# Moving key preparation, buffers, gates, table and first loads at the seams between four stages of one kernel

## The diff under test

It does five things. The keys and values of layer 2 (`K`) are made in stretch one, near its end, instead of ahead of stretch two. The last turn of a loop writes `tile_y` and `dest` to places of its own and each of its three tiles to its own bank of PSUM, and is scattered tile by tile; the counter `y_free` is gone, and VectorE waits on the stores themselves. In stretch two `T` stands ahead of `R`, and the sum of the two choices is formed in `logits3`. The table takes fewer dependent steps, and VectorE releases it before the experts' numbers are written. The first four tiles are loaded by two queues, SyncE's and ScalarE's, two each. The words of both lists are also in a new order, the `C` words are gone, and the last batch's outputs are added and stored in two parts.

```diff
 ORDER_A = words(
...
-    "Y13 R10 L01 Y23 Z03 Z22 Z13 L11 Z32 R20 Z23 L02 L21 L31 L12 Z33 L22 L03 R01 L32 L13 L23 R11 R02 L33 R21 R03 R12 "
-    "R13 R22 R23 ")
...
+    "Y13 L01 R10 Y23 Z03 Z22 Z13 L11 Z32 R20 Z23 L02 L12 L21 K0 L31 Z33 L22 L03 K1 R01 L32 L13 K2 L23 R02 R11 L33 "
+    "R21 R03 R12 R13 K3 R22 R23 ")
 ORDER_C = words(
-    "K0 K1 K2 K3 D00 D01 D10 D02 F0 Q00 D11 Q10 D12 H00 H10 Q01 Q02 Q11 M00 D03 C10 H01 M10 D13 C10 O00 Q12 H11 H02 "
-    "O10 H12 F1 G0 M01 E00 M02 E10 C10 E20 E30 B00 M11 M12 O01 B10 O02 W0 S00 O11 G1 S10 O12 Q03 E01 Q13 E11 C50 S20 "
-    "G2 E21 S30 H03 E31 A00 B01 H13 A10 A20 B11 M03 C00 W1 E02 E12 S01 A30 E22 J00 M13 S11 O03 S21 J10 E32 B02 L00 "
-    "O13 S31 G3 L10 A01 E03 A11 E13 A21 A31 B12 E23 W2 J01 S02 E33 B03 S12 B13 C20 S22 W3 S32 S03 S13 S23 J11 L01 "
-    "A02 A12 C00 R0 A22 T0 S33 A32 L11 A03 A13 J02 A23 R1 J12 T1 A33 L02 L12 J03 C40 C40 R2 T2 J13 L03 L13 R3 T3 ")
+    "D00 D01 D10 D02 F0 Q00 Q10 D11 D12 H00 H10 Q01 Q02 Q11 M00 D03 H01 M10 O00 D13 Q12 H11 H02 H12 O10 F1 G0 M01 "
+    "M02 E00 E10 E20 E30 M11 M12 B00 O01 O02 B10 W0 S00 O11 G1 S10 O12 E01 Q03 G2 Q13 E11 S20 E21 S30 H03 E31 A00 "
+    "B01 H13 A10 A20 B11 M03 E02 W1 E12 S01 A30 E22 J00 M13 S11 S21 O03 J10 S31 O13 E32 L00 A01 B02 L10 G3 E03 A11 "
+    "E13 A21 A31 B12 E23 W2 T0 J01 S02 E33 B03 S12 S22 B13 W3 S32 S03 S13 S23 J11 L01 R0 A02 A12 A22 S33 A32 L11 A03 "
+    "A13 J02 A23 T1 R1 A33 J12 L02 L12 J03 T2 R2 J13 L03 L13 T3 R3 ")
...
     def tile_table(self, tiles):
 
         dve, w, s, c = self.dve, self.w, self.s, self.c
-        n_f, ends, ends2 = w.tiles8[:, 0, :], w.tiles8[:, 1, :], w.tiles8[:, 2, :]
-
-        c.link(dve.tensor_tensor(n_f, w.run[0:1, :], w.small8[0:1, R_BASE, :], ALU.subtract))
-        c.link(dve.tensor_scalar(n_f, n_f, float(P - 1), None, ALU.add))
-        c.link(dve.tensor_copy(w.tiles_i[:, :], n_f))
+        n_f, ends, ends2, skip = (w.tiles8[:, i, :] for i in range(4))
+
+        c.link(dve.tensor_tensor(w.tiles_i[:, :], w.run[0:1, :], w.tile_base[:, :], ALU.subtract))
         c.link(dve.tensor_scalar(w.tiles_i[:, :], w.tiles_i[:, :], P.bit_length() - 1, None, ALU.arith_shift_right))
-        c.link(dve.tensor_copy(ends, w.tiles_i[:, :]))
-
-        a, b = ends, ends2
+        c.link(dve.tensor_copy(n_f, w.tiles_i[:, :]))
+        c.mark(dve.tensor_scalar(skip, n_f, -1.0, float(TILES_E), ALU.mult, ALU.add))
+        a, b, other = n_f, ends, ends2
         for step in (1, 2, 4):
             c.mark(dve.tensor_copy(b[:, 0:step], a[:, 0:step]))
             c.link(dve.tensor_tensor(b[:, step:], a[:, step:], a[:, 0:NE - step], ALU.add))
-            a, b = b, a
+            a, b, other = b, other, b
 
         last = NE - 1
-        no = bcast(w.tile_no[:, 0:tiles], 2, last)
-        end = bcast(a[:, 0:last], 1, tiles)
+        no = w.tile_no[:, 0:tiles]
         free = w.V1[0:1].rearrange("o k g i d -> o (k g i d)")
-        past, starts = (free[:, i * tiles * last:(i + 1) * tiles * last].rearrange("o (n e) -> o n e", e=last) for i in range(2))
-        expert, start = (free[:, (2 * last + i) * tiles:(2 * last + i + 1) * tiles] for i in range(2))
-        c.link(dve.tensor_tensor(past, no, end, ALU.is_ge))
-        c.mark(dve.tensor_reduce(expert, past, AX.X, ALU.add))
-        c.link(dve.tensor_tensor(starts, past, end, ALU.mult))
-        c.link(dve.tensor_reduce(start, starts, AX.X, ALU.max))
-        c.link(dve.tensor_tensor(start, w.tile_no[:, 0:tiles], start, ALU.subtract))
-        c.link(dve.scalar_tensor_tensor(start, expert, float(TILES_E), start, ALU.mult, ALU.add))
-        c.mark(dve.tensor_copy(w.table[:, 0, 0:tiles], expert))
-        c.link(dve.tensor_copy(w.table[:, 1, 0:tiles], start))
-        dve.sem_inc(s.table_ready, 1)
+        past, skipped = (free[:, i * tiles * last:(i + 1) * tiles * last].rearrange("o (n e) -> o n e", e=last) for i in range(2))
+        extra, expert = (free[:, (2 * last + i) * tiles:(2 * last + i + 1) * tiles] for i in range(2))
+        c.link(dve.tensor_tensor(past, bcast(no, 2, last), bcast(a[:, 0:last], 1, tiles), ALU.is_ge))
+        c.link(dve.tensor_tensor(skipped, past, bcast(skip[:, 0:last], 1, tiles), ALU.mult))
+        c.link(dve.tensor_reduce(extra, skipped, AX.X, ALU.add))
+        dve.tensor_tensor(w.table[:, 1, 0:tiles], no, extra, ALU.add).then_inc(s.table_ready, 1)
+        c.link(dve.tensor_reduce(expert, past, AX.X, ALU.add))
+        c.link(dve.tensor_copy(w.table[:, 0, 0:tiles], expert))
...
+PARTS = [(k, 0, NT) for k in range(NB - 1)] + [(NB - 1, 0, NT // 2), (NB - 1, NT // 2, NT)]
+
+
 def add_outputs(dve, w):
 
-    for k in range(NB):
+    for i, (k, a, b) in enumerate(PARTS):
         dve.wait_ge(w.outputs_loaded[k], 16 * 3)
-        dve.tensor_tensor(w.x[:, k], w.x[:, k], tile4(w.prob[:, 2 * k, :]), ALU.add).then_inc(w.first_added, 1)
-        dve.wait_ge(w.first_added, k + 1)
-        dve.tensor_tensor(w.x[:, k], w.x[:, k], tile4(w.prob[:, 2 * k + 1, :]), ALU.add).then_inc(w.result, 1)
+        dve.tensor_tensor(w.x[:, k, a:b], w.x[:, k, a:b], tile4(w.prob[:, 2 * k, :])[:, a:b], ALU.add).then_inc(w.first_added, 1)
+        dve.wait_ge(w.first_added, i + 1)
+        dve.tensor_tensor(w.x[:, k, a:b], w.x[:, k, a:b], tile4(w.prob[:, 2 * k + 1, :])[:, a:b], ALU.add).then_inc(w.result, 1)
...
+    def keys2(k):
+
+        q.open_ta()
+        pe.matmul(w.ta[:, 0:S], sq(w, "k2"), w.cT[:, k, :], start=True, stop=True).then_inc(s.ta_full, 1)
+        q.open_td()
+        pe.matmul(w.td[0:S, 0:P], w.cT[:, k, :], sq(w, "v2"), start=True, stop=True).then_inc(s.td_full, 1)
+        q.pairs(k, w.cx[:, k, :], sc)
...
+    def keys2(k):
+        act.wait_ge(s.keys_ready, NB)
+        a.empty_ta(w.k0T[:, k, :], n=S, bias=col(w, "k2"))
...
+    def keys2(k):
+        d.take_td()
+        d.td_done(dve.tensor_tensor(w.v0[:, k, :], w.td[0:S, 0:P], row(w, "v2")[0:S], ALU.add))
+        dve.sem_inc(sc.v_ready, 1)
+        d.take_pairs(k, sc)
...
-    def keys(k):
-        q.open_ta()
-        pe.matmul(w.ta[:, 0:S], sq(w, "k2"), w.cT[:, k, :], start=True, stop=True).then_inc(s.ta_full, 1)
-        q.open_td()
-        pe.matmul(w.td[0:S, 0:P], w.cT[:, k, :], sq(w, "v2"), start=True, stop=True).then_inc(s.td_full, 1)
-        q.pairs(k, w.cx[:, k, :])
...
+    spread3(0)
+    spread3(1)
...
         c.link(dve.scalar_tensor_tensor(left, w.hot[:, 0, k], REPLACED, lg, ALU.mult, ALU.add))
         d.first_max(left, w.hot[:, 1, k], m2)
         dve.tensor_tensor(e2, m2, m1, ALU.subtract).then_inc(s.route_shifted, 1)
+        dve.tensor_tensor(w.both[:, :, :], w.hot[:, 0, k], w.hot[:, 1, k], ALU.add).then_inc(s.route_ready, 1)
...
     def rows3(k):
-        dve.tensor_tensor(w.both[:, :, :], w.hot[:, 0, k], w.hot[:, 1, k], ALU.add).then_inc(s.route_ready, 1)
         d.positions(k)
...
+def tile_starts(eng, w, first, n):
+
+    return [eng.value_load(w.table[0:1, 1, bass.ds(first + j, 1)], min_val=0, max_val=TILES_ALL - 1) for j in range(n)]
+
+
+def load_tile(eng, w, s, rows, tile, j):
+
+    eng.dma_start(w.tile_rows[:, j, :], rows[bass.ds(tile * P, P), :]).then_inc(s.rows_loaded, 16)
+
+
+def load_first(eng, w, s, rows, half, table_ready, scattered):
+
+    eng.wait_ge(table_ready, 1)
+    tiles = tile_starts(eng, w, half * HALF, HALF)
+    for sem, n in scattered:
+        eng.wait_ge(sem, n)
+    for j, tile in enumerate(tiles):
+        load_tile(eng, w, s, rows, tile, half * HALF + j)
+
+
 def loop_sync(sp, w, s, rows, turns, table_ready, scattered):
 
-    def tiles(first):
-        return [sp.value_load(w.table[0:1, 1, bass.ds(first + j, 1)], min_val=0, max_val=TILES_ALL - 1) for j in range(UNROLL)]
-
-    def load(tile, j):
-        sp.dma_start(w.tile_rows[:, j, :], rows[bass.ds(tile * P, P), :]).then_inc(s.rows_loaded, 16)
-
     def load_turn(first):
-        for j, tile in enumerate(tiles(first)):
-            load(tile, j)
-
-    sp.wait_ge(table_ready, 1)
-    first_tiles = tiles(0)
-    for sem, n in scattered:
-        sp.wait_ge(sem, n)
-    for j, tile in enumerate(first_tiles):
-        load(tile, j)
+        for j, tile in enumerate(tile_starts(sp, w, first, UNROLL)):
+            load_tile(sp, w, s, rows, tile, j)
+
+    load_first(sp, w, s, rows, 0, table_ready, scattered)
...
 def loop_gpsimd(pool, w, s, turns):
 
-    def scatter(it, half, tiles):
-        pool.wait_ge(s.y_out, 2 * it + 3 + half)
-        pool.wait_ge(s.dest_ready, 2 * it + 1 + half)
+    def scatter(it, half, part, tiles, place=0):
+        pool.wait_ge(s.y_out, 2 * it + 3 + part)
+        pool.wait_ge(s.dest_ready, 2 * it + 1 + part)
         pool.sem_inc(s.scatter_open, 1)
         for j in tiles:
-            pool.indirect_dma_start(w.outputs[:, :], bass.IndirectOffsetOnAxis(ap=w.dest[:, j:j + 1], axis=0),
-                                    w.tile_y[:, j, :], None).then_inc(s.y_stored[half], 16)
-
-    pool.sem_inc(s.y_free, 2)
```

(134 more changed lines are left out.)

12 lines of the change are left out of this document (6 added, 6 removed), and 8 rows, old and new, of the table ORDER_A.

## What the kernel has to compute

```python
# layer 0: attention of 16 heads with a mask; all 8 experts computed, the two best mixed per token
# layer 1: attention with a softmax over the queries, two layer norms; one expert (128->512->128, gelu) per token
# layer 2: one head, the 32 largest of the 77 scores kept; the expert is fixed by the position in the sequence
def _read(query, mem_state, top_k, Wq, bq, Wk, bk, Wv, bv, Wo, bo):
    q = query @ Wq.T + bq
    k = mem_state @ Wk.T + bk
    v = mem_state @ Wv.T + bv
    ...
# layer 3: attention of 16 heads without projections of keys; two experts (128->344->128, silu gate) per token
    logits = xt @ Ws + bs
    topk_w, topk_idx = jax.lax.top_k(logits, K)
    topk_w = jax.nn.softmax(topk_w, axis=-1)
    g = jnp.einsum('td,edf->tef', xt, Wg)
    u = jnp.einsum('td,edf->tef', xt, Wu)
    ...
# every part's result is added to x times tanh of its gate
```

## Baseline

| | before |
|---|---|
| median of 3 runs | 833.24 us (830.37 to 833.84) |
| the profiled execution | 833.44 us, span 831.5 us |
| PE busy | 656.8 us (79%) |
| DVE busy | 579.5 us (70%) |
| ACT busy | 291.5 us (35%) |
| POOL busy | 213.7 us (26%) |
| granted clock of PE, mean | 0.88 |

### Its profile

How to read it: one execution, slowest core, us unless ns; L and a number is a source line. 1 busy time by engine, 2 the same in 40 slices (tenths; PEclk the granted TensorE clock), 3 DMA queues, 4 the chain that set the end, 5 groups by cost and what they waited for, 6 DMA issues and landing times.

```text
span 831.5 us, 12376 instructions
## 1 busy us (share of the span) xinstructions
PE 656.8 (79%) x3714; PEld 434.7 (52%) x3714; DVE 579.5 (70%) x1820; ACT 291.5 (35%) x672; POOL 213.7 (26%) x224
## 2 busy tenths in 40 slices
PE   3898878789778898757788865899898972399991
PEld 2555453454343443335688443676775641399990
DVE  4839687957897778786454469389869676277773
ACT  3051321335325265422474343224231421134430
POOL 4121000321030230124144510121201255234441
PEclk9999999999979989975799556999999975599996
DMA  8999997000000000000121100000005000111225
GB/s 274 278 211 176 192 208 110 0 1 1 0 2 0 26 14 0 1 0 30 40 73 39 60 0 1 0 2 1 1 1 212 21 31 32 48 51 51 57 55 164
DMA packets 67992, 51.24 MB, mean 62 GB/s; under 512 B 4960, under 2 KB 65308, under 8 KB 67689
## 3 DMA queue, kind: packets, MB, share of 16 engines
q1 hardware_dynamic: 62313, 42.35, 24.2%
q0 software_dynamic: 3520, 7.27, 2.7%
q10 hardware_dynamic: 2112, 1.05, 0.4%
HBM read 21.04 MB, written 29.61 MB: 61 GB/s over the span
## 4 chain that ended last, share of the span: by engine, by line
PE 44%; DVE 37%; issue 6%; DMA 4%; ACT 3%; SPq 2%; POOL 2%; DVEq 2%; POOLq 0%; ACTq 0%
PE pa L533 5%; PE pa L1047 5%; PE pa L1930 5%; DVE x L701 5%; PE py L548 5%; PE td L583 4%; DVE shifted L741 4%; DVE g L739 4%; PE pa L516 3%; DVE bn_st L637 3%; PE py L1941 3%; PE td L491 2%; DVE nmax L1377 2%; PE py L1058 2%; POOL rows L918 2%
## 5 line engine op out<-in xcount | busy, mean ns | idle before, releaser
L903 POOL TENSOR_TENSOR rstd_x<-var,mhalf 128x4 f32<-128x4 f32 x32 | 33.3, 1040 | 282.3 <-DVE var L644 282.3
L1769 POOL DMA_INDIRECT outputs<-qT,dest x62 | 62.4, 1006 | 102.9 <-DVE dest L1861 92.5
L1930 PE MATMUL pa<-xnT,shifted 128*128 128x128 f32 x652 | 82.3, 281 | 1.5 <-ACT xnT L1890 1.5
L1047 PE MATMUL pa<-qT,K 128*128 128x512 f32 (+1 forms) x160 | 76.8, 620 | 6.5 <-ACT prob L1172 3.5
L1930 PEld LDWEIGHTS pa<-xnT,shifted 128*128 128x128 f32 x652 | 78.7, 198 | 2.3 <-issue 1.2
L860 ACT ACTIVATE xn_rows<-x,shift_x,rstd_x 128x128 f32<-128x128 f32 x128 | 52.6, 484 | 66.8 <-POOL shift_x L905 66.8
L1172 ACT ACTIVATE prob<-pa,nmax 128x512 f32<-128x512 f32 (+1 forms) x80 | 54.3, 685 | 43.3 <-DVE nmax L1377 42.6
L739 DVE TENSOR_REDUCE g<-pa 128x8 f32<-128x616 f32 x64 | 50.8, 794 | 15.3 <-PE pa L516 14.4
L877 ACT ACTIVATE prob<-pa 128x512 f32<-128x512 f32 (+1 forms) x96 | 48.9, 609 | 34.3 <-PE pa L533 34.3
L1377 DVE TENSOR_REDUCE nmax<-pa 128x1 f32<-128x512 f32 (+1 forms) x80 | 52.3, 686 | 10.2 <-PE pa L1047 10.1
L1941 PE MATMUL py<-shifted,prob 128*128 128x128 f32 x418 | 56.3, 279 | 3.5 <-DVE prob L1852 2.7
(11 more groups left out here) (236 smaller groups left out, 1226.5 us busy)
## 6 DMA issues: line engine op xcount, KB each, us to landing
rows<-no_row SPq DMA_DIRECT2D x2, 10400.0 KB, 96.0
big<-in_big SPq DMA_DIRECT2D x1, 4288.0 KB, 13.7
qT<-rows SPq DMA_DIRECT2D x64, 65.0 KB, 1.9
big<-in_big SPq DMA_DIRECT2D x1, 4112.0 KB, 14.9
prob<-outputs SPq DMA_DIRECT2D x8, 256.0 KB, 4.4
x<-in_x SPq DMA_DIRECT2D x4, 256.0 KB, 6.5
W<-in_W SPq DMA_DIRECT2D x2, 512.0 KB, 3.5
prob<-outputs ACTq DMA_DIRECT2D x4, 256.0 KB, 5.7
```

The source lines that it names most:

```text
L1047: pe.matmul(w.pa[0:n, g, :], w.K1[:, k % 2, g].rearrange("p c h j -> p (c h j)")[:, c:c + n], w.qT[:, k], start=True, stop=True).then_inc( ...
L1769: pool.indirect_dma_start(w.outputs[:, :], bass.IndirectOffsetOnAxis(ap=w.dest[:, j:j + 1], axis=0), w.tile_y[:, j, :], None).then_inc(s.y ...
L1930: mm = pe.matmul(w.pa[:, bank, i * P:(i + 1) * P], first[:, j, (half * nc + i) * P:(half * nc + i + 1) * P], w.tile_rowsT[:, j * P:(j + 1) ...
```

## Timing with the edit

The edit saved 1.1% of the run time.

| | before | changed |
|---|---|---|
| median, timed on the same chip | 829.67 us | 822.61 us |
| ratio to before, 95% interval | 1 | 0.9892 (0.9865 to 0.9919) |
| the profiled execution | 833.44 us, span 831.5 us | 820.5 us, span 818.7 us |
| PE busy | 656.8 us | 646.5 us |
| DVE busy | 579.5 us | 577.4 us |

The change makes the kernel faster by 1.1%, some 9 us. One of the changed kernel's eight runs was a slow one of 1723.21 us, whose cause no trace shows; it counts in the median (821.63 us without it) and not in the ratio, which is that of the means of the other runs. The two medians alone differ by 7 us.

The account below looks back on a forecast made before the run. At the four seams chains of small dependent steps, not an engine, bound the kernel. 9 - 4 + 3 + 5.4 + 2 + 0.5 - 1, nearly 15 us, takes 833.24 to about 818 us; 806 to 828 us for 8 in 10.

Parts of the forecast that it names:

- Gates first: Before loop two: with gates computed under the ranking, the last scatter starts at about 699.4 us, not 704.78; 5.4 us less.
- a part of 2 us: Before loop two: the gates ahead of the earlier ranking and the two load queues give 2 us more.
- The keys in stretch one: In stretch one: the moved keys cost something on a chain of short PE and DVE steps; 4 us given back.
- Nine us at the end of loop one: Loop one's end to first queries: own places, last scatters about 5 us earlier, outputs normalised during spreading, keys gone; 9 us less.
- Three us before loop one: Before loop one: fewer table steps, half the register loads and half the load issues save an estimated 3 us.
- The unread matmuls: Before loop two: without the 27 unread matmuls PE's granted clock may fall earlier; 1 us allowed as a cost.
- The halved last store: At the last store: storing it in halves gives 0.5 us.
- The slower rival: Start of layer 2's experts: clock stays low, eating all gains, about 838 us; slower by over 0.5% was given 0.05.

## Afterwards

### Why the prediction was right in the time and wrong in its terms

The prediction was 818 us, and the median is 822.61 us; the ratio to the kernel before is 0.9892 (0.9865 to 0.9919). The forecast of 15 us was too large against the 9 us measured. One gain was right, one a little overrated and one nearly absent, one cost was rated at half, and gains that had no term or the wrong sign made up for part of it. That the time came out so near is in part luck, since an unforeseen 5 us in stretch one set off the underrated cost, and the kernel before, at a median of 829.67 us, was itself faster than the 833.24 us that the sum started from.

The main cause of the measured gain that a run isolates is the gates of layer 3 made ahead of the ranking. With only that order undone (each batch's gates directly behind its ranking) the ratio was 0.9955 instead of 0.9892, 5.2 us of 832 us, known to about 3 us either way. Before, GpSimd idled 4.12, 4.09 and 3.58 us ahead of the scatters of the last three batches, each time until VectorE had the gates; now it idles 2.33, 0.75 and 0.99 us, until it has the positions. In the trace the stretch from the last transposition of layer 3's attention to the last batch's first scatter went from 35.0 to 27.3 us, and back to 35.0 us with only the gates' order undone.

- **Gates first: right.** The sum had 5.4 us for the last batch and a part of 2 us for the earlier ones and the load queues; 5.2 us were timed for the gates, and 7.7 us show in the trace. What bounds there now is GpSimd's chain of scatters, eight for a batch at 1.26 us each, with gaps of 1 to 2 us between the batches.

- **The keys in stretch one: the step that failed most.** The prediction let them cost 4 us there. With only the keys put back ahead of stretch two the ratio was 0.9786 (0.9759 to 0.9813), 8.8 us faster than the changed kernel. The chain of waits in stretch one shows why: PE stands on it, each batch's keys take 2.5 us of it, and the last ranking starts at 393.2 us with them and at 385.2 us without. The trace of before already had PE's short matmuls on that chain at 0.56 of the clock (360 to 390 us), close to the lower of its levels, 1.2 GHz, so PE's full time of three batches was the cost to take, 7.7 us. Loop one too takes longer with the keys in stretch one: 49.8 to 50.3 us from its first matmul to its last in the runs that have them there, 48.2 to 49.1 us in the others.

- **Nine us at the end of loop one: near in size, by parts that hide each other.** The prediction gave that seam 9 us, for the freed last turn and the keys gone, and the seam did gain 7.9 us in the trace (23.5 to 15.6 us from the last output matmul to the first queries). It had the last scatters start 5 us earlier; against the loop's last matmul they start 3.5 us earlier. It had the spreading of the gates on PE hide the load and the norm of the outputs; now the spreading takes 3.69 us, and PE idles 9.75 us for the norm. And it took the keys (11 us of PE in the trace of before) off a chain that had another beside it: with the keys put back the seam is 16.7 us, so their going is worth 1.1 us. With the keys moved but GpSimd waiting for the stores at every turn's end, as before, the seam is 17.2 us; the 2.4 us timed for it are not clear of the noise. With the keys, that wait and the last turn's shared places all put back it is 20.3 us. Each part hides more than half of the other's gain, because the stores, the load of the outputs and the first norm run beside PE's chain and come next; the keys' move paid 8 us of the trace for a way that the freed last turn had nearly emptied. Which part of the remaining 3.2 us to the 23.5 us of before lies in the order of the words and which in the moment at which PE's clock falls stays open.

- **Three us before loop one: nearly nothing.** From the last ranking to loop one's first matmul it takes 14.1 us before and 13.5 us now. The table became 0.9 us shorter (from 3.90 us to 3.02 us) and its release came before the experts' numbers. But the first loads also wait for the last scatters to land: before, the last of these started at 396.0 us and the loads were issued at 398.6 us; in the changed kernel at 399.0 and 401.3 us, though the table was released at 397.93 us, and SyncE waited 2.0 us for the scatters. With a landing of 2.3 us the scatters of the kernel before came an estimated 0.3 us ahead of the table's way, and that caps the gain. In the changed kernel the loads no longer even come last: PE's first work of loop one, at 404.85 us, waits for VectorE's last addition to `x`, which stands behind the keys of the fourth batch on PE. The table and the two queues were not run by themselves.

- **The unread matmuls: the cost did not show.** The prediction allowed 1 us for a clock that falls earlier. With the 27 matmuls put back the time does not fall: the ratio was 0.9924, 2.7 us above the changed kernel, though the two intervals overlap. Ahead of loop two the granted clock is 0.59 without them, 0.63 with them and 0.60 in the kernel before; ten of them hold the ranking of batch 2 for 3.80 us.

- **The halved last store: 0.5 us, hidden by the load ahead of it.** From the landing of the last load of outputs to the end it takes 5.6 us before and 5.3 us now. But that load took 6.2 us before and 7.7 us now (7.4 to 8.4 us in the other runs), so behind loop two's first matmul 0.4 us were lost; why the load is longer stays open.

- **No term: the new order of stretch one.** With the keys put back, stretch one differs from before in little but the order of its words (and one constant of the table), and its last ranking starts at 385.2 us instead of 390.2 us. In all the runs with the new order the last maximum of layer 1's softmax comes at 338.9 to 340.0 us, before at 345.6 us. The prediction read that list for the keys alone. It was not run by itself, so its timed size is not known.

- **The slower rival did not come.** The prediction's strongest way to a slower time, 838 us, was PE's clock held at its lower level through the start of layer 2's experts. The granted clock from 8 to 48 us behind the first queries is 0.60 before and 0.56 now, near the lower level both times, and the stretch from the first queries to the end of layer 3's attention takes 193.4 us before and 192.6 us now.

The single undoings don't add up: 5.2 us for the gates, 2.4 us for the wait and 2.7 us for the unread matmuls, less 8.8 us for the keys, is 1.5 us, where 9 us were measured. With each known to about 3 us part of this can be noise; the rest is where parts cover for each other, as at the end of loop one, and the order of the words, about 5 us in the trace.

### What to carry to other kernels

Work moved out of a seam costs what it takes at its new place, at the clock granted there: look whether its engine stands on the chain of waits at that place before counting on idle time. When two parts of a change shorten the same seam, size each with the other done, since the next chain beside it (here the stores, the loads and the first norm) sets what is left. Make first what a slow queue waits for: the eight scatters of a batch needed gates and positions, not the table, and giving them these ahead of the rest was the gain. A shorter chain gains only down to the next wait of the same instruction, so look up all its waits, as with the loads that waited for both the table and the scatters, and then all that the work behind it waits for.

### What the runs showed of the hardware

- Two queues in place of one for four loads of 65 KB saved issue time alone: ahead of loop two the issues took 1.8 us before (715.94 to 717.76 us) and 0.8 us now (703.43 to 704.20 us), and the last landing took 1.91 and 2.24 us. The Trainium skill, Trainium Kernel Development and Optimization, section "Key Constraints", says that the queues share the same DMA engines and that issuing from several saves only the sequencer's issue time; the trace agrees.
- A short idle stretch went with a lower clock: with the keys of layer 2 right behind loop one, PE showed a granted clock of 0.90 from 450 to 460 us after 0.39 us without work, and one of 0.58 after 0.87 us, and the same six matmuls (the selections of the second batch) went from 1.08 to 1.51 us. The runs show the two together, at one seam each, not which activity the chip judged by.
